# A retention and feed-forward block on one core: the loop over column chunks without a fixed slot, the next image's statistics in PSUM, and the values behind q

## The chip, the cores and the metric

The kernel runs on one core of a Trainium2 chip. The metric is the time on the device in microseconds. The kernel before takes 3702.35 us (median of 3 runs).

## The reference

The input x is [8, 80, 80, 256] in float32: 8 images of 80 x 80 tokens with 256 channels. Per image:

```
h = layer_norm(x) @ qkv_w + qkv_b;  q, k, v = split(h)          # 8 heads of 32 channels
out_h[h,w] = sum_H (q[h,w] . k[H,w]) * decay_h[head,h,H] * v[H,w]   # along columns
out_w[h,w] = sum_W (q[h,w] . k[h,W]) * decay_w[head,w,W] * v[h,W]   # along rows
x = x + ((out_h + out_w) * 0.5 @ proj_w + proj_b) * gamma
x = x + gelu(layer_norm(x) @ ffn_w1 + ffn_b1) @ ffn_w2 + ffn_b2
```

There is no softmax: scores are multiplied by a fixed decay and then by the values.

## The kernel before

An image's 6400 tokens are 25 strips of 256 tokens (STRIPS), two tiles of 128 each. The engines run their own instruction streams, written out by hand and tied by semaphores; each stream walks the same list of slots. An image has three stages.

**The QKV stage** (`a_slot`, slots 2 to 25) works strip by strip. TensorE transposes the normalised strip s + 1 (L565), and makes q, k and v of strip s with 12 matmuls each (`qk_products`, `v_product`; both by `split_product`, L573, which computes in fp32r with a high and a low part). ScalarE evicts q and k (L834), takes the high part of the transposed strip (L799) and normalises later strips (`normalise_first`, L803). VectorE evicts v with its bias into v_stage (`stage_v`, L1021), makes the low part (L1001) and the layer norm's mean and variance; SyncE writes v to DRAM, and loads it back in chunks with the tokens of a line on the partitions (`load_v`, L396). The products of a strip alternate between two PSUM banks: k of a strip waits until v of the strip before has been evicted, v until q has, the next q until k has.

**The retention** works on chunks of 5 lines (400 tokens) of one half of the heads: 4 combinations of half and direction, 16 chunks each, 64 in an image. For a chunk TensorE makes the scores (`scores`, L597: 20 products of 32 x 80, which the trace shows as 40 matmuls), VectorE multiplies them with the decay into probs (`products`, L1012, two instructions), TensorE multiplies with v (`values`, L609, again 40), and ScalarE stores the result (`store`, L820). Scores of a chunk wait for the products of the one before, whose banks they share; values wait for v's load, for the store of the chunk before, and for their own chunk's products. The first 13 chunks lie in the QKV stage: A_SCORES gives their slots (5, 7, 8, 10, 11, 13, 14, 16, 18, 19, 21, 22 and 24), and A_VALUES puts the values of a chunk one slot later. In slots 8, 11, 14, 19 and 22 there are both: values of one chunk and scores of the next. The chunks from 13 on run between the stages. Of these, chunks 16 to 47, the column direction, need copies of q and k in line order, by GpSimd (L491) and ScalarE (L826); TensorE runs them in a hardware loop of 8 iterations with 4 chunks each (`column_scores`, L626, `column_values`, L638). The other engines have them written out. From chunk 32 on, GpSimd also adds the two directions (L496).

**The last stage** (`c_slot`, slots 0 to 27) holds the last 16 chunks (12 of them in its slots 0 to 11), the output projection, the second layer norm and the feed-forward layer. In a slot s TensorE makes the projection of strip s (L573), transposes strip s - 2, makes the down product of strip s - 3 (L711) and the up product of strip s - 2 (L573). VectorE adds the projection to the input (L1042, `mid_done`), takes the low part of the transposed strip (L1001, `lo_done`), and makes the statistics for strip s: bn_stats (L930), bn_aggr (L934) and 1/sqrt by three Newton steps on tiny tiles (`chain_second`, L967 to L983), with the variance and the root in two columns each of PSUM bank 7, behind the 400 that scores use. GpSimd adds biases (L483) and makes low parts (L505, L524).

The start of the next image is put into this stage: at its slots 22 and 25 VectorE takes the moments of the next image's first two pairs of strips, and at slots 23 and 26 the chain for each (`chain_first`, L936 to L959). `chain_first` is the same calculation for up to four tiles, on tiles in SBUF (var_eps, neg_half, newton, rstd1), and it is the one that the QKV stage uses for all other pairs. At slot 24 TensorE transposes the next image's first strip (`transposes_first(b + 1, 0)`), behind a wait for the low part of strip 22 of its own image, from the same PSUM bank.

The loop on TensorE is opened in this way:

```
with nc.Fori(FIRST_COL // VBUF, LAST_PASS // VBUF, engines=bass.OrderedEngineSet([mybir.EngineType.PE]),
             head_slot={mybir.EngineType.PE: 0}) as four:
```

Of the kernel before, what the change touches and what calls it, by code (L numbers as in the profile page):

```python
# [6 lines left out]
ALU = mybir.AluOpType  # L7
# [3 lines left out]
I32 = mybir.dt.int32  # L11
# [4 lines left out]
EPS = 1e-5  # L16
# [14 lines left out]
def build(nc, x, decay_h, decay_w, qkv_w, qkv_b, proj_w, proj_b, ln1_g, ln1_b, ln2_g, ln2_b,  # L31
# [85 lines left out]
    with ExitStack() as ctx:  # L117
# [64 lines left out]
        var_eps2, root2 = bank[7][:, CH:CH + T], bank[7][:, CH + T:CH + 2 * T]  # L182
# [27 lines left out]
        def strip_no(b, s):  # L210
            return b * STRIPS + s
# [329 lines left out]
        def _(pe):  # L541
# [150 lines left out]
            def a_slot(b, s, first=False):  # L692
                if in_image(s + 1):
                    transposes_first(b, s + 1)
                if in_image(s):
                    qk_products(b, s, 0, first)
                    if s in A_SCORES:
                        scores(b, A_SCORES[s])
                    qk_products(b, s, 1, first)
                    if s in A_VALUES:  # L700
                        values(b, A_VALUES[s])
                    v_product(b, s, first)
# [65 lines left out]
            def image(b, more):  # L768
# [9 lines left out]
                with nc.Fori(FIRST_COL // VBUF, LAST_PASS // VBUF, engines=bass.OrderedEngineSet([mybir.EngineType.PE]),  # L778
                             head_slot={mybir.EngineType.PE: 0}) as four:
# [16 lines left out]
        def _(act):  # L796
# [41 lines left out]
            def a_slot(b, s):  # L838
# [4 lines left out]
                if in_image(s):  # L843
                    evict_qk(b, s, 0)
                for u in normed[:1]:
                    normalise_first(b, u)
# [4 lines left out]
                if s in A_VALUES:  # L851
                    store(b, A_VALUES[s])
# [66 lines left out]
        def _(dve):  # L919
# [40 lines left out]

            def chain_second(b, s):

                n = strip_no(b, s)
                mv, rstd, shift = mv2[:, s % 2], rstd2[:, s % 2], shift2[:, s % 2]
                nh, t, y = neg_half[:, 0:T], newton[:, 0:T], root2
                dve.wait_ge(mv2_done, (n + 1) * T)
                dve.tensor_scalar(var_eps2, mv[:, :, 1], EPS, None, ALU.add).then_inc(chain2_step, 1)  # L967
                dve.wait_ge(chain2_step, n * CHAIN2 + 1)
                dve.tensor_scalar(y.bitcast(I32), var_eps2.bitcast(I32), -0.5, RSQRT_SEED,
                                  ALU.mult, ALU.add).then_inc(chain2_step, 1)  # L970
                dve.tensor_scalar(nh, var_eps2, -0.5, None, ALU.mult).then_inc(chain2_step, 1)
                done = 3
                for _ in range(NEWTON_STEPS):
                    for step in (lambda: dve.tensor_tensor(t, y, nh, ALU.mult),
                                 lambda: dve.tensor_tensor(t, y, t, ALU.mult),
                                 lambda: dve.scalar_tensor_tensor(out=y, in0=t, scalar=1.5, in1=y,  # L976
                                                                  op0=ALU.add, op1=ALU.mult)):
                        dve.wait_ge(chain2_step, n * CHAIN2 + done)
                        step().then_inc(chain2_step, 1)
                        done += 1  # L980
                dve.wait_ge(chain2_step, n * CHAIN2 + done)
                dve.tensor_copy(rstd, y).then_inc(root_taken, 1)
                dve.scalar_tensor_tensor(out=shift, in0=mv[:, :, 0], scalar=-1.0, in1=y,  # L983
                                         op0=ALU.mult, op1=ALU.mult).then_inc(shift2_done, 1)
# [53 lines left out]
            def c_slot(b, s, more):  # L1038
# [30 lines left out]
                if more and s in (STRIPS - 2, STRIPS + 1):  # L1069
                    chain_first(b + 1, (s - (STRIPS - 2)) // 3)  # L1070
# [68 lines left out]
```

## Time and profile before

| | |
|---|---|
| median of 3 runs | 3702.35 us (3696.03 to 3709.52) |
| the profiled execution | 3699.76 us, its span 3698.0 us |
| mean granted TensorE clock | 0.983 of full |
| TensorE matmuls busy | 3526.4 us, 95% |
| TensorE weight loads busy | 3341.9 us, 90% |
| VectorE busy | 2602.4 us, 70% |
| ScalarE busy | 2149.7 us, 58% |
| GpSimd busy | 1777.0 us, 48% |

The busy times are shares of the whole span, over stages of different kinds. The idle time of an engine is put down to what ended it: a line of another engine that released a semaphore, a DMA, or "issue", which is time in which the engine waited for nothing that the profile shows. The granted clock is told as a share of full speed (2.4 GHz); its lower level is 0.5 (1.2 GHz).

### The profile page before, as it was taken

How to read it: one execution, taken by the hardware profiler on the slowest of the kernel's cores; microseconds unless marked ns; L12 is line 12 of the kernel's file. 1: busy time of each engine (PE TensorE's matmuls, PEld its weight loads, DVE VectorE, ACT ScalarE, POOL GpSimd, SP SyncE). 2: the span in 40 equal slices, each digit the busy share in tenths (PEclk: the TensorE clock that was granted, in tenths of full speed). 3: DMA queues.
4: the chain of work that ended last, by engine and by line, in shares of the span. 5: the costliest groups of instructions: out<-in, count | busy, mean ns of one | idle time of the engine just before them, and what ended most of it. 6: DMA issues, size and time to landing. Idle time of an engine off the chain costs nothing.

```text
span 3698.0 us, 144930 instructions
## 1 busy us (share of the span) xinstructions
PE 3526.4 (95%) x61812; PEld 3341.9 (90%) x61812; DVE 2602.4 (70%) x7799; ACT 2149.7 (58%) x4170; POOL 1777.0 (48%) x1518
## 2 busy tenths in 40 slices
PE   7989999899998999989999899998999989999899
PEld 7979999799997999979998799987999879998799
DVE  5687666776668766686666866668666686666865
ACT  4565665556556566565665656656565565655655
POOL 0067820678106781067810677106770167702677
PEclk9999999899999999999999999999999999999999
DMA  3332223322233223332233322333223332233321
GB/s 106 102 102 76 78 87 101 93 76 78 87 100 101 72 78 89 99 101 71 75 96 97 96 76 73 97 97 95 76 70 100 100 93 77 67 111 96 92 75 55
DMA packets 408940, 324.62 MB, mean 88 GB/s; under 512 B 27776, under 2 KB 387456, under 8 KB 408448
## 3 DMA queue, kind: packets, MB, share of 16 engines
q1 hardware_dynamic: 408448, 317.71, 29.4%
q8 instruction: 352, 5.77, 0.7%
q14 instruction: 140, 1.15, 0.1%
HBM read 212.75 MB, written 104.86 MB: 86 GB/s over the span
## 4 chain that ended last, share of the span: by engine, by line
PE 84%; DVE 10%; issue 2%; ACT 2%; SPq 0%; DMA 0%; POOL 0%; ACTq 0%; DVEq 0%; POOLq 0%
PE ps L573 45%; PE ps L711 16%; DVE probs L1012 5%; PE ps L597 5%; PE ps L609 5%; PE ps L638 5%; PE ps L565 5%; PE ps L626 4%; ACT img L820 2%; DVE bn L930 1%; DVE img L1042 1%; DVE rstd L952 0%; DVE newton L951 0%; ACT cols L826 0%; DVE ps L976 0%
## 5 line engine op out<-in xcount | busy, mean ns | idle before, releaser
L1012 DVE TENSOR_TENSOR probs<-ps,decay 80x800 f32<-80x800 f32 (+2 forms) x1024 | 960.0, 977 | 144.4 <-PE ps L626 82.1
L491 POOL COPY cols<-img 128x400 f32<-128x400 f32 x256 | 229.1, 899 | 1366.6 <-PE ps L573 1180.9
L524 POOL TENSOR_TENSOR act_t<-img,act_t 128x512 fp32r<-128x512 f32 x400 | 518.6, 1296 | 426.6 <-ACT act_t L899 408.8
L895 ACT ACTIVATE img<-ps,up_bias 128x256 f32<-128x256 f32 x800 | 332.3, 466 | 640.2 <-PE ps L573 639.8
L573 PE MATMUL ps<-h_t,w_qkv 128*128 128x256 f32 x4608 | 627.1, 288 | 2.2 <-DVE shared L1021 0.2
L711 PE MATMUL ps<-w_down,act_t 128*128 128x256 f32 x4800 | 623.2, 286 | 4.3 <-POOL act_t L524 4.3
L573 PE MATMUL ps<-h_t,w_up 128*128 128x256 f32 x4800 | 621.8, 287 | 1.7 <-DVE h_t L1001 1.7
L573 PEld LDWEIGHTS ps<-h_t,w_up 128*128 128x128 f32 x4800 | 602.2, 196 | 2.9 <-DVE h_t L1001 2.8
L711 PEld LDWEIGHTS ps<-w_down,act_t 128*128 128x128 f32 x4800 | 586.2, 191 | 13.8 <-ACT img L895 4.9
L573 PEld LDWEIGHTS ps<-h_t,w_qkv 128*128 128x128 f32 x4608 | 569.5, 190 | 14.6 <-issue 5.0
L834 ACT ACTIVATE img<-ps,qk_bias 128x256 f32<-128x256 f32 x800 | 333.9, 468 | 295.4 <-PE ps L573 295.4
L1001 DVE TENSOR_TENSOR h_t<-ps,h_t 128x512 fp32r<-128x512 f32 x392 | 270.8, 691 | 210.4 <-ACT h_t L799 208.3
L573 PE MATMUL ps<-w_proj,ret_t 128*128 128x256 f32 x2400 | 323.1, 284 | 6.8 <-POOL ret_t L505 6.8
L826 ACT ACTIVATE cols<-img 128x400 f32<-128x400 f32 x256 | 238.7, 933 | 136.1 <-PE ps L626 127.6
L573 PE MATMUL ps<-w_qkv,h_t 128*128 128x256 f32 x2304 | 316.9, 287 | 0.0
L573 PEld LDWEIGHTS ps<-w_proj,ret_t 128*128 128x128 f32 x2400 | 301.8, 192 | 10.1 <-POOL ret_t L505 8.2
L799 ACT ACTIVATE h_t<-ps 128x512 fp32r<-128x512 f32 x392 | 230.1, 587 | 136.2 <-PE ps L565 133.0
L573 PEld LDWEIGHTS ps<-w_qkv,h_t 128*128 128x128 f32 x2304 | 288.3, 191 | 11.4
L626 PE MATMUL ps<-cols 32*80 32x80 f32 x10240 | 267.0, 249 | 33.0 <-issue 21.7
L626 PEld LDWEIGHTS ps<-cols 32*80 32x80 f32 x10240 | 230.2, 158 | 71.2 <-issue 45.2
L1021 DVE TENSOR_TENSOR shared<-ps,v_bias 128x512 f32<-128x512 f32 x200 | 137.9, 690 | 211.6 <-PE ps L573 211.6
L1059 DVE TENSOR_TENSOR img<-ps,img 128x512 f32<-128x512 f32 x200 | 138.2, 691 | 196.7 <-PE ps L711 196.6
(81 smaller groups left out, 5265.6 us busy)
## 6 DMA issues: line engine op xcount, KB each, us to landing
v_own<-v_rows SPq DMA_DIRECT2D x432, 200.0 KB, 2.8
img<-in_x SPq DMA_DIRECT2D x232, 256.0 KB, 2.8
v_rows<-shared SPq DMA_DIRECT2D x400, 128.0 KB, 2.2
out<-img SPq DMA_DIRECT2D x200, 256.0 KB, 2.2
shared<-in_x SPq DMA_DIRECT2D x168, 256.0 KB, 3.0
shared<-v_rows SPq DMA_DIRECT2D x80, 200.0 KB, 2.5
img<-in_L_conv_ffn_w SPq DMA_DIRECT2D x2, 512.0 KB, 8.1
img<-in_L_conv_qkv_w SPq DMA_DIRECT2D x1, 768.0 KB, 6.1
```

The source lines that it names most:

```text
L491: pool.tensor_copy(by_line(cols[:, i % 2, j]), lines((q_img, k_img)[j], i)).then_inc(copied[ON_POOL], 1)
L524: pool.tensor_tensor(act_t[:, 1, ks], act_f[:, ks], act_t[:, 0, ks].bitcast(F32), ALU.subtract).then_inc(act_lo[half], 1)
L565: last = pe.transpose(t_bank[:, k * STRIP + t * P:k * STRIP + (t + 1) * P], x_norm[:, t, k * P:(k + 1) * P], ident[:, :])
L573: last = pe.matmul(o, left(a, k), right(c, k), start=(i == 0), stop=(i == len(terms) - 1))
L626: last = pe.matmul(bank[bank_of(FIRST_COL + j, e)][:H, l * W:(l + 1) * W], k[rows, l], q[rows, l], start=True, stop=True, skip_group_check ...
L711: last = pe.matmul(rot[1][:, t * C:(t + 1) * C], act_t[:, a, k, t * P:(t + 1) * P], w_down[:, c, k, :], start=(t == 0 and k == 0 and (a, c ...
L799: act.activation(h_of(phase, s)[:, 0], by_chunk_of_c(t_bank), ACT.Copy).then_inc(hi_done, 1)
L826: act.activation(by_line(cols[:, i % 2, j]), lines((q_img, k_img)[j], i), ACT.Copy).then_inc(copied[ON_ACT], 1)
L834: last = act.activation(dst[:, g, s * STRIP:(s + 1) * STRIP], src[:, g * STRIP:(g + 1) * STRIP], ACT.Identity, bias=qk_bias[:, j * KC + g: ...
L895: last = act.activation(act_f[:, k], rot[half][:, i * STRIP:(i + 1) * STRIP], ACT.Gelu, bias=up_bias[:, k:k + 1])
L1001: dve.tensor_tensor(h[:, 1], by_chunk_of_c(t_bank), h[:, 0].bitcast(F32), ALU.subtract).then_inc(lo_done, 1)
L1012: dve.tensor_tensor(probs[:, i % 2, heads].rearrange("p e (l n) -> p e l n", l=LINES), ps[:H, first:last + 1, 0:CH].rearrange("p e (l n) - ...
```

## The change

Three edits.

1. The loop over column chunks is opened with `pe.Fori`, on the same engine and with the same bounds and body, without head_slot.
2. The chains for the next image at slots 23 and 26 of the last stage are made by a new function, `chain_ahead`, which works as `chain_second` did, with variance and root in PSUM bank 7. Both call the common `chain_in_bank`. The root's column lies 2T behind the variance's in place of T, for up to four tiles. `chain_first` stays for all chains of the QKV stage.
3. In the QKV stage TensorE makes the values of a chunk directly behind q, ahead of the next chunk's scores and of k; before they stood between k and v. ScalarE's store of them moves from the end of its slot to behind the eviction of q.

```
-        var_eps2, root2 = bank[7][:, CH:CH + T], bank[7][:, CH + T:CH + 2 * T]
...
                 if in_image(s):
                     qk_products(b, s, 0, first)
+                    if s in A_VALUES:
+                        values(b, A_VALUES[s])
                     if s in A_SCORES:
                         scores(b, A_SCORES[s])
                     qk_products(b, s, 1, first)
-                    if s in A_VALUES:
-                        values(b, A_VALUES[s])
                     v_product(b, s, first)
...
-                with nc.Fori(FIRST_COL // VBUF, LAST_PASS // VBUF, engines=bass.OrderedEngineSet([mybir.EngineType.PE]),
-                             head_slot={mybir.EngineType.PE: 0}) as four:
+                with pe.Fori(FIRST_COL // VBUF, LAST_PASS // VBUF) as four:
...
                 if in_image(s):
                     evict_qk(b, s, 0)
+                if s in A_VALUES:
+                    store(b, A_VALUES[s])
                 for u in normed[:1]:
                     normalise_first(b, u)
                 if in_image(s):
                     evict_qk(b, s, 1)
                 for u in normed[1:]:
                     normalise_first(b, u)
-                if s in A_VALUES:
-                    store(b, A_VALUES[s])
...
+            def chain_in_bank(mv, rstd, shift, tiles, step, steps_before, done):
+
+                ve, y = bank[7][:, CH:CH + tiles], bank[7][:, CH + 2 * T:CH + 2 * T + tiles]
+                nh, t = neg_half[:, 0:tiles], newton[:, 0:tiles]
+                dve.tensor_scalar(ve, mv[:, 0:tiles, 1], EPS, None, ALU.add).then_inc(step, 1)
+                dve.wait_ge(step, steps_before + 1)
+                dve.tensor_scalar(y.bitcast(I32), ve.bitcast(I32), -0.5, RSQRT_SEED,
+                                  ALU.mult, ALU.add).then_inc(step, 1)
+                dve.tensor_scalar(nh, ve, -0.5, None, ALU.mult).then_inc(step, 1)
+                n = 3
+                for _ in range(NEWTON_STEPS):
+                    for op in (lambda: dve.tensor_tensor(t, y, nh, ALU.mult),
+                               lambda: dve.tensor_tensor(t, y, t, ALU.mult),
+                               lambda: dve.scalar_tensor_tensor(out=y, in0=t, scalar=1.5, in1=y,
+                                                                op0=ALU.add, op1=ALU.mult)):
+                        dve.wait_ge(step, steps_before + n)
+                        op().then_inc(step, 1)
+                        n += 1
+                dve.wait_ge(step, steps_before + n)
+                dve.tensor_copy(rstd[:, 0:tiles], y).then_inc(root_taken, 1)
+                dve.scalar_tensor_tensor(out=shift[:, 0:tiles], in0=mv[:, 0:tiles, 0], scalar=-1.0, in1=y,
+                                         op0=ALU.mult, op1=ALU.mult).then_inc(done, 1)
+
             def chain_second(b, s):
                 n = strip_no(b, s)
                 dve.wait_ge(mv2_done, (n + 1) * T)
+                chain_in_bank(mv2[:, s % 2], rstd2[:, s % 2], shift2[:, s % 2], T, chain2_step, n * CHAIN2, shift2_done)
+
+            def chain_ahead(b, p):
+
+                n, tiles = b * PAIRS1 + p, len(pair_strips(p)) * T
+                dve.wait_ge(mv1_done, tiles1(b, p))
+                chain_in_bank(mv1[:, p % 2], rstd1[:, p % 2], shift1[:, p % 2], tiles, chain1_step, n * CHAIN1, shift1_done)
...
                 if more and s in (STRIPS - 2, STRIPS + 1):
-                    chain_first(b + 1, (s - (STRIPS - 2)) // 3)
+                    chain_ahead(b + 1, (s - (STRIPS - 2)) // 3)
```

## Rows read from the trace of the kernel before

**Rows 1.** The page, part 1: busy time, share and instructions.

```profile
PE 3526.4 (95%) x61812; PEld 3341.9 (90%) x61812; DVE 2602.4 (70%) x7799; ACT 2149.7 (58%) x4170; POOL 1777.0 (48%) x1518
```

**Rows 2.** Windows of image 0: QKV stage, then the entry of the loop.

```profile
core 0: us, PE busy (x) PEld busy (x) DVE busy (x) ACT busy (x) POOL busy (x), PEclk, DMA share, GB/s
40.00:184.00 144.00, 143.71 (x1980) 137.42 (x1979) 95.43 (x303) 83.08 (x181) 0.00 (x0) 1.00 0.35 101
191.00:206.00 15.00, 12.16 (x360) 10.77 (x360) 8.51 (x9) 6.21 (x9) 6.38 (x7) 0.66 0.28 79
```

**Rows 3.** Timeline of TensorE, image 0: start us, us; first two iterations' heads.

```profile
193.84 0.96 PE L626 MATMUL ps<-cols 32*80 32x80 f32 x40 [2.91 <-issue]
...
204.88 1.26 PE L626 MATMUL ps<-cols 32*80 32x80 f32 x40
```

**Rows 4.** Window: the last seven iterations of image 7's loop.

```profile
3404.10:3460.32 56.22, 50.60 (x2244) 43.03 (x2245) 52.31 (x57) 42.34 (x55) 41.32 (x42) 1.00 0.42 121
```

**Rows 5.** Groups by form: VectorE's two products of a chunk between the stages.

```profile
L1012 DVE TENSOR_TENSOR probs<-ps,decay 80x1200 f32<-80x1200 f32 x312 | 434.8, 1394 | 0.0
...
L1012 DVE TENSOR_TENSOR probs<-ps,decay 80x400 f32<-80x400 f32 x312 | 178.0, 571 | 106.0 <-PE ps L626 82.1 <-PE ps L597 18.5
```

**Rows 6.** Windows: the loops of the eight images, entry wait included.

```profile
646.36:722.72 76.36, 68.95 (x2565) 59.51 (x2566) 60.18 (x65) 48.56 (x62) 47.14 (x47) 0.82 0.37 104
...
sum 567.24, PE 500.82 PEld 429.32 DVE 480.05 ACT 385.28 POOL 374.53; mean PE 62.60 PEld 53.67 DVE 60.01 ACT 48.16 POOL 46.82
```

**Rows 7.** Waits: who waited for whom, total us, times, longest.

```profile
PE ps L626 <- issue: 21.7, 15, 3.0
...
PE ps L565 <- DVE h_t L1001: 14.9, 7, 2.1
...
PE ps L609 <- issue: 5.5, 8, 1.0
...
PE ps L597 <- issue: 2.8, 8, 0.5
```

**Rows 8.** The page, part 3: packets of TensorE's instructions, MB, share.

```profile
q8 instruction: 352, 5.77, 0.7%
```

**Rows 9.** DMA queues from 206 to 260 us, complete.

```profile
q1 hardware_dynamic: 3994, 6.56, 41.7%
q14 instruction: 1, 0.01, 0.0%
```

**Rows 10.** Timeline of VectorE, image 1, slot 23 of the last stage.

```profile
929.38 1.25 DVE L946 TENSOR_SCALAR rstd<-var_eps 128x4 int32<-128x4 int32 x1
...
930.86 1.15 DVE L951 TENSOR_TENSOR newton<-newton,neg_half 128x4 f32<-128x4 f32 x1
932.05 1.22 DVE L952 SCALAR_TENSOR_TENSOR rstd<-newton,rstd 128x4 f32<-128x4 f32 x1
```

**Rows 11.** Line L976 of chain_second: duration ns, min/median/max.

```profile
L976 DVE SCALAR_TENSOR_TENSOR ps<-newton,ps x600: 165/166/166, 276.7 to 3674.2; 128x2 f32<-128x2 f32 x150
```

**Rows 12.** Windows: 6 us behind slot 24's wait, in images 0 and 1.

```profile
473.40:479.40 6.00, 3.87 (x34) 3.89 (x34) 5.40 (x24) 4.24 (x9) 0.12 (x1) 1.00 0.14 46
935.99:941.99 6.00, 6.00 (x38) 6.00 (x39) 4.00 (x20) 3.59 (x9) 0.72 (x1) 0.72 0.14 46
```

**Rows 13.** Timeline of TensorE in the QKV stage, image 0.

```profile
96.12 1.69 PE L573 MATMUL ps<-h_t,w_qkv 128*128 128x256 f32 x12
97.66 1.60 PE L573 MATMUL ps<-w_qkv,h_t 128*128 128x256 f32 x12
...
101.06 0.96 PE L597 MATMUL ps<-img 32*80 32x80 f32 x40
101.94 1.69 PE L573 MATMUL ps<-h_t,w_qkv 128*128 128x256 f32 x12
103.56 0.90 PE L609 MATMUL ps<-probs,v_own 80*32 80x80 f32 x40
```

**Rows 14.** Timeline of SyncE's queue: the load of v for those values.

```profile
96.60 0.40 SPq L396 DMA_DIRECT2D v_own<-v_rows  x1
```

**Rows 15.** Line L396, loads of v: us from issue to landing.

```profile
DMA to landing us min/median/max: 2.4/2.8/6.2
```

More of the change, by code:

```diff
@@ L961, in chain_second @@
             def chain_second(b, s):
                 n = strip_no(b, s)
-                mv, rstd, shift = mv2[:, s % 2], rstd2[:, s % 2], shift2[:, s % 2]
-                nh, t, y = neg_half[:, 0:T], newton[:, 0:T], root2
                 dve.wait_ge(mv2_done, (n + 1) * T)
[L967 to L984, printed above, removed]
+                chain_in_bank(mv2[:, s % 2], rstd2[:, s % 2], shift2[:, s % 2], T, chain2_step, n * CHAIN2, shift2_done)
[3 more added lines that the diff above has]
+                chain_in_bank(mv1[:, p % 2], rstd1[:, p % 2], shift1[:, p % 2], tiles, chain1_step, n * CHAIN1, shift1_done)
```

## The prediction

> **What bounds the kernel now.** I read the page first: TensorE is busy for 3526.4 of 3698.0 us [rows 1], so about 170 us of idle time and whatever the clock takes are all that an edit of the order can win. Then windows by stage, to see where that lies. In the QKV stage TensorE is busy for 143.71 of 144 us at full clock; the stretch in which it enters its loop over the column chunks, 15 us long, has it busy for 12.16 us at a mean granted clock of 0.66 [rows 2]. The timeline shows why: 2.91 us of idle time stand ahead of the loop's first matmul, released by "issue", that is by nothing another engine does, and the loop's second iteration begins 11.04 us after the first [rows 3]. An undisturbed loop is seen in the last image: its last seven iterations take 56.22 us at clock 1.00 [rows 4], 8.03 each. VectorE's pace is close to that: a chunk's two products take 1.394 + 0.571 = 1.965 us, the four chunks of an iteration 7.86 [rows 5]. So the loop is bound by VectorE, and TensorE has hardly anything with which to catch up after a stall.
>
> The eight loops, from the end of the last matmul ahead of each, take 567.24 us together, image 1 the longest with 76.36 us at clock 0.82 [rows 6]. Without entry loss each would take 7.86 + 56.22 = 64.08 us, together 512.6. **The entry costs 54.6 us**, some 20 of it idle (the issue waits ahead of L626 are 21.7 us in 15 waits, the longest 3.0 [rows 7]; with some 0.2 us for each of the seven that are no entries, 20.3 are left for the eight that are), the rest a clock at its lower level of 1.2 GHz.
>
> The third loss lies at strip 24 of the last stage, where TensorE waits seven times, 14.9 us in all, for L1001 of VectorE [rows 7]. VectorE is late because of chain_first for the next image: its L946, L951 and L952 (of four columns, all operands in SBUF, beside GpSimd's work) take 1.25, 1.15 and 1.22 us there [rows 10]. The same steps of chain_second, with one operand in PSUM, never take over 0.166 us in 600 instances [rows 11], most of which lie beside GpSimd's work. After five of the seven waits TensorE then runs at 0.72 of its clock for 6 us, after the other two at 1.00 (one of either kind is shown) [rows 12].
>
> **The change, part by part.**
>
> *The loop without head_slot.* It removes the alignment and the branch over the padding; body, waits and order stay. The head is then reached in sequence. The whole excess of 54.6 us goes, and instead boundaries of blocks are crossed in the first iteration, in fast code of 80 instructions per microsecond. Their price is seen just behind the loop, where the same kind of code runs straight: two crossings per image, 5.5 us and 2.8 us in eight waits each [rows 7], so 0.52 us on average. How many? Counted in the program, an image is 11,217 TensorE instructions and the first head is the 4,690th, so the heads fall on places 82, 35, 0, 209, 162, 115, 68 and 21 of a block; the body of about 665 holds two boundaries, or three where the head lies past place 103 (images 3, 4, 5): 19 in all. Bounds of a crossing: nothing (hidden under VectorE's pace) to 1.0 us (the longest). I take the later one of the pair, 5.5 / 8 = 0.69 us, since it too has a whole block of fast code ahead of it: 19 x 0.69 = 13.1 us. **Gain 54.6 - 13.1 = 41.5 us.** This assumes that the clock stays at full level, as it does across the two crossings behind the loop. The Trainium skill ("Runtime: NRT & Kernel Launch", section "Instruction fetch mechanics") calls the cost of crossing a block "mostly hidden"; by that the 19 crossings would cost nothing and the sum would be 13.1 us better, but the waits in mid-group behind the loop speak against it.
>
> *chain_ahead in bank 7.* Fourteen calls, seven at strip 23 and seven at 26. It adds one copy of about 0.16 us, and no step has two SBUF operands any more. The first call loses 1.25 + 1.15 + 1.22 - 3 x 0.17 = 3.1 us, and L1001 behind it is done that much earlier; the wait was 2.13 us. What is late next? The scaled strip (ScalarE's normalise for the next image) starts with the same chain and moves ahead with it, and the down product, 24 matmuls, covers the rest. So the wait goes entirely: 14.9 us, and with it the lower clock behind five of them, (1 - 0.72) x 6 = 1.7 us each, 8.4 us. The second call finds GpSimd idle and nobody waiting: nothing. Bank 7 has no scores at strips 23 and 26 (the last are at strip 11), so nothing new is waited for. **Gain 23.3 us**; bounds 0 (something else is late by as much) to 25. The later column of the scratch in chain_second changes nothing.
>
> *The values behind q.* The number of matmuls stays. A full-array group of 12 that is followed by small ones takes 1.62 us to the next start (101.94 to 103.56), one followed by its like 1.54 (96.12 to 97.66) [rows 13]. Values and scores fall into the same slot five times an image (strips 8, 11, 14, 19, 22); putting them side by side removes one such change: 40 x 0.08 = **3.2 us**. In the other slots only the place changes. Waits: values need the products of the slot before and so do the scores that already stand at that place without a wait; v's load has less lead. A typical one is issued at 96.60 and used at 103.56, in future 2.5 us sooner, at 101.06 [rows 13, 14]; loads land after 2.4 to 6.2 us, median 2.8 [rows 15]. So 4.46 us of lead cover nearly all, and a few may come late by tenths: 0 to 2 us in all, taken as 0. On SyncE nothing is reordered. On ScalarE the store now stands ahead of normalise_first and of the eviction of k, and waits for the values at most 0.9 us; behind it is queued the eviction of k, whose bank is next needed by the next strip's q, 2 us and more later. Nothing for GpSimd. Bounds of this part: -2 to +4 us.
>
> **Sum.** 41.5 + 23.3 + 3.2 = 68.0 us off the profiled execution's 3699.76 us (span 3698.0): 3631.8. That execution is 0.07% under the median of the runs, 3702.35, so for the median **3634 us**, 1.8% faster.
>
> **Rivals.**
>
> *The clock still falls at the entry* (for: waits for VectorE's products stand ahead of the loop already, and the crossings add to them; against: the two crossings behind each loop have not lowered it by themselves). Then only idle time is saved, 20.3 - 13.1 = 7.2 us in place of 41.5, and the result is 3668.
>
> *The chain's gain is taken by another wait at strip 24* (ScalarE's normalise or the proj product's sum being late by itself). 23.3 us less: 3657.
>
> *Crossings are free*, as with slack against VectorE: 3621.
>
> *The resident window is too small, slower.* The trace shows that at least four blocks stay (the loop's three and the prefetched next). If it is exactly four, the four-block bodies of images 3, 4, 5 throw out their own head, and each of 21 back edges waits for it as the entry does now, 2.5 us, with three crossings of 0.69 us behind it: 4.6 us each, 97 us, and 3731 in place of 3634; more if the clock falls too. It decides from the first loop whose head lies past place 103. Against: nothing in the trace shows a limit. The Trainium skill speaks on both sides: the section named above gives TensorE 128 KiB, eight blocks, but also says that a taken branch "whose target isn't in the current 2-page window" forces a fetch; the three-block bodies without any fetch contradict two pages.
>
> *The change doesn't do what it says*: the loader could still move a head that lies within a few places of a boundary (image 2); one image, 6 us. It is within the range.
>
> **Chances.** The forecast 0.60, crossings free 0.08, clock falls 0.14, chain's gain taken 0.09, window too small 0.07, rest 0.02. The range 3614 to 3668 takes in the first four with their bounds and the spread of the runs, some 7 us to each side. A measurement can tell about 0.3%, 11 us, from no change. Faster by more: 0.91; within: 0.02; slower: 0.07.
>
> **What would show it.** The idle time ahead of L626 at each entry should fall from over 2 us to under 0.3, with short waits by issue of 0.3 to 1.0 us in mid-group of the first iteration; the eight loops should sum to about 525 us at clock 1.00; instruction packets still about 350. L1001 should release no wait at strip 24, and chain_ahead's steps should take under 0.2 us. In the QKV stage values should start directly behind q, without idle time ahead. Wrong would be: a clock of 0.66 at the entries (first rival), instruction packets in the loops of images 3 to 5 (the slower one), or a wait of 2 us at strip 24 with another releaser.

## The result and the profile after

The changed kernel takes **3672.6 us** (median of 4 runs, 3671.04 to 3674.99) beside 3699.19 us for the kernel before in the same session (4 runs, 3694.45 to 3709.52): ratio 0.9924, 95% interval 0.9906 to 0.9943. It is faster by 27 us, where 68 were forecast, and lies above the range. The profiled execution took 3672.76 us, its span 3671.0 at a mean granted clock of 0.981. The page after, parts 1 and 3, answers to [rows 1, 8]:

```profile
span 3671.0 us, 144936 instructions
...
PE 3522.3 (96%) x61812; PEld 3342.0 (91%) x61812; DVE 2587.0 (70%) x7813; ACT 2158.4 (59%) x4170; POOL 1778.1 (48%) x1518
...
q8 instruction: 351, 5.75, 0.7%
```

As many matmuls, and as many packets of instructions but for one. The mean clock did not rise (0.983 before), although the forecast wanted the loops at full clock. So the first view to read is the same windows by stage in both traces, cut at the same instructions: the loops from the end of the last matmul ahead of each to the loop's last; the QKV stage and the last stage meet at the start of the image's last down product. Of before, first the QKV stages, then the last stages (its loops are in [rows 6]):

```profile
sum 1223.24, PE 1187.21 PEld 1127.87 DVE 818.41 ACT 664.44 POOL 14.20; mean PE 148.40 PEld 140.98 DVE 102.30 ACT 83.06 POOL 1.77
...
sum 1903.93, PE 1838.05 PEld 1784.58 DVE 1303.25 ACT 1099.98 POOL 1388.31; mean PE 229.76 PEld 223.07 DVE 162.91 ACT 137.50 POOL 173.54
```

Of after, in the same order:

```profile
sum 1217.55, PE 1179.35 PEld 1125.49 DVE 823.17 ACT 672.76 POOL 14.13; mean PE 147.42 PEld 140.69 DVE 102.90 ACT 84.09 POOL 1.77
...
sum 1881.70, PE 1834.82 PEld 1782.06 DVE 1284.25 ACT 1099.77 POOL 1388.52; mean PE 229.35 PEld 222.76 DVE 160.53 ACT 137.47 POOL 173.56
```

And the eight loops of after, three of them (columns as in [rows 2]) and their sum:

```profile
188.75:262.41 73.66, 66.67 (x2564) 57.16 (x2565) 60.11 (x65) 48.32 (x62) 47.18 (x47) 0.86 0.38 108
646.67:719.19 72.52, 64.80 (x2564) 55.61 (x2565) 60.02 (x65) 48.34 (x62) 46.93 (x47) 0.88 0.39 111
1101.00:1167.44 66.44, 58.33 (x2564) 49.44 (x2565) 59.90 (x65) 47.89 (x62) 46.70 (x47) 1.00 0.41 118
...
sum 568.16, PE 507.88 PEld 434.33 DVE 478.92 ACT 385.90 POOL 375.42; mean PE 63.48 PEld 54.29 DVE 59.87 ACT 48.24 POOL 46.93
```

Before to after: the QKV stage 5.7 us shorter, the last stage 22.2 shorter, **the loops 0.9 longer** (567.24 to 568.16), together the 27.0 by which the spans differ. The whole miss lies in the loops. Images 2 and 6 are nearly as short as forecast (66.44 and 67.25 us at clock 1.00, where 64.08 + 13.1 / 8 = 65.7 had been the forecast's mean); the other six average 72.4 us at clock 0.86 to 0.90. What happens at an entry is seen on the timeline of TensorE, image 0:

```profile
188.72 0.96 PE L625 MATMUL ps<-cols 32*80 32x80 f32 x40
189.88 0.47 PE L637 MATMUL ps<-probs,shared 80*32 80x80 f32 x13 [0.20 <-DVE probs L1019]
191.27 0.74 PE L637 MATMUL ps<-probs,shared 80*32 80x80 f32 x27 [0.92 <-issue]
...
193.78 0.53 PE L625 MATMUL ps<-cols 32*80 32x80 f32 x16
195.40 0.67 PE L625 MATMUL ps<-cols 32*80 32x80 f32 x24 [1.10 <-issue]
196.00 1.54 PE L637 MATMUL ps<-probs,v_own 80*32 80x80 f32 x40
```

The 2.91 us ahead of the loop [rows 3] are gone. In their place are two stalls in mid-group, 0.92 and 1.10 us. From 191.27 to 195.40 lie 27 + 40 + 40 + 16 = 123 matmuls, with their loads 246 instructions: one block. TensorE uses it up in 3.0 us and gets the next 4.13 us after it entered it. Then the clock falls: values take 1.54 us in place of 0.90, and stay so for 20.5 us. The clock's records show it at its lower level for 13.7 to 20.5 us in six of the eight loops; before it was all eight, for 6.8 to 13.7 us in seven and 27.3 in image 1 [rows 6]. Together that is 106.0 us after and 95.4 before. Who waited for whom, in total us, times, longest, of TensorE in after:

```profile
PE ps L625 <- issue: 7.5, 13, 1.6
...
PE ps L637 <- issue: 3.8, 4, 1.7
PE ps L637 <- DMA shared<-v_rows: 3.5, 2, 2.2
...
PE ps L608 <- DMA v_own<-v_rows: 2.4, 5, 0.7
...
PE ps L572 <- DVE h_t L1008: 1.0, 4, 0.2
```

The waits by issue in the loops are 11.3 us (7.5 + 3.8), where the forecast had 13.1, and the entries' 21.7 are gone [rows 7]. One more stall of the same kind is put down to VectorE: in image 5 TensorE waits 1.50 us at 2462.22, although the products it needs ended at 2460.83 and its first load of the group ran at 2460.89; a block's boundary lies there. A new one of 3.5 us stands at the loop's first values, for the v of chunk 15 (images 1 and 6; 2.20 us at 649.80). The wait at strip 24 for the low part, 14.9 us in [rows 7], is gone.

The step at strip 24, image 0:

```profile
473.67 3.11 PE L710 MATMUL ps<-w_down,act_t 128*128 128x256 f32 x24
476.62 0.60 PE L564 MATMUL ps<-ident,img 128*128 128x128 f32 x4
476.98 3.11 PE L572 MATMUL ps<-h_t,w_up 128*128 128x256 f32 x24
```

The transposes follow the down product without a gap, and the up product follows them. VectorE's steps of four columns, groups by form, now with one operand in bank 7:

```profile
L972 DVE SCALAR_TENSOR_TENSOR ps<-newton,ps 128x4 f32<-128x4 f32 x42 | 7.0, 166 | 1.5
L971 DVE TENSOR_TENSOR newton<-ps,newton 128x4 f32<-128x4 f32 x42 | 6.8, 162 | 1.5
```

166 and 162 ns beside the 1.22 and 1.15 us of [rows 10], on average over all 42, the ones beside GpSimd's work included. It was GpSimd's work and not the place in SBUF alone that made the steps slow. The same line of the kernel before has a median of 161 ns, as most of its instances lie in the QKV stage, where GpSimd is hardly busy:

```profile
L951 DVE TENSOR_TENSOR newton<-newton,neg_half x312: 160/161/1149, 7.0 to 3369.7; 128x4 f32<-128x4 f32 x144, 128x2 f32<-128x2 f32 x12
```

And in [rows 10] L951 and L952 end at 932.01 and 933.27 us, just behind GpSimd's operations of the same moment, which end at 931.99 and 933.24. The Trainium skill ("SBUF — State Buffer", section "Who interferes with whom") describes a port pair that VectorE and GpSimd share under an exclusive lock, and says that a VectorE instruction with two SBUF inputs contends for it with a GpSimd instruction that reads SBUF. This trace agrees, with 1.15 us against 0.162.

### The profile page after: what moved, and what is told of

Read it like the earlier page. It is cut to its first block, busy times and chain, and to the rows that moved or that the text cites. A ratio compares the mean times of both kernels' runs of the same rounds, so it can differ in the third digit from the quotient of the medians.

```text
span 3671.0 us, 144936 instructions
## 1 busy us (share of the span) xinstructions
PE 3522.3 (96%) x61812; PEld 3342.0 (91%) x61812; DVE 2587.0 (70%) x7813; ACT 2158.4 (59%) x4170; POOL 1778.1 (48%) x1518
## 3 DMA queue, kind: packets, MB, share of 16 engines
q14 instruction: 140, 1.15, 0.1%
## 4 chain that ended last, share of the span: by engine, by line
PE 85%; DVE 8%; ACT 3%; issue 2%; DMA 1%; POOL 1%; SPq 0%; ACTq 0%; DVEq 0%; POOLq 0%
PE ps L572 45%; PE ps L710 16%; PE ps L637 5%; PE ps L596 5%; PE ps L608 5%; DVE probs L1019 5%; PE ps L564 5%; PE ps L625 4%; ACT img L818 2%; DVE bn L928 1%; ACT cols L824 0%; DMA v_own<-v_rows 0%; DVE shared L1028 0%; DVE img L1049 0%; SPq L467 0%
## 5 line engine op out<-in xcount | busy, mean ns | idle before, releaser
L572 PE MATMUL ps<-h_t,w_qkv 128*128 128x256 f32 x4608 | 641.7, 289 | 2.4 <-DVE shared L1028 1.1
L710 PE MATMUL ps<-w_down,act_t 128*128 128x256 f32 x4800 | 623.1, 286 | 4.3 <-POOL act_t L523 4.3
L572 PE MATMUL ps<-h_t,w_up 128*128 128x256 f32 x4800 | 614.4, 285 | 1.0 <-DVE h_t L1008 1.0
L710 PEld LDWEIGHTS ps<-w_down,act_t 128*128 128x128 f32 x4800 | 585.9, 191 | 13.8 <-ACT img L893 4.9
L572 PEld LDWEIGHTS ps<-h_t,w_up 128*128 128x128 f32 x4800 | 594.6, 193 | 2.3 <-DVE h_t L1008 2.0
L572 PEld LDWEIGHTS ps<-h_t,w_qkv 128*128 128x128 f32 x4608 | 572.3, 190 | 21.2 <-issue 5.2
L572 PE MATMUL ps<-w_proj,ret_t 128*128 128x256 f32 x2400 | 327.6, 287 | 8.2 <-POOL ret_t L504 8.2
L572 PEld LDWEIGHTS ps<-w_proj,ret_t 128*128 128x128 f32 x2400 | 305.9, 194 | 12.0 <-POOL ret_t L504 10.7
L572 PE MATMUL ps<-w_qkv,h_t 128*128 128x256 f32 x2304 | 307.8, 283 | 0.0
L572 PEld LDWEIGHTS ps<-w_qkv,h_t 128*128 128x128 f32 x2304 | 290.3, 192 | 0.0
```

The source lines that it names most:

```text
L572: last = pe.matmul(o, left(a, k), right(c, k), start=(i == 0), stop=(i == len(terms) - 1))
L710: last = pe.matmul(rot[1][:, t * C:(t + 1) * C], act_t[:, a, k, t * P:(t + 1) * P], w_down[:, c, k, :], start=(t == 0 and k == 0 and (a, c ...
```

## The experiments

Sixteen kernels ran. Ratios are to the kernel before on the same chip; sums of stages and counts of loops with a lower clock are from one profiled execution each. e1 to e4 ran on one chip, e5 to e8 on another, e9 to e12 and e13 to e16 on two more.

### One part of the change at a time

**e1_loop_only**: the kernel before with edit 1 alone.

```
-                with nc.Fori(FIRST_COL // VBUF, LAST_PASS // VBUF, engines=bass.OrderedEngineSet([mybir.EngineType.PE]),
-                             head_slot={mybir.EngineType.PE: 0}) as four:
+                with pe.Fori(FIRST_COL // VBUF, LAST_PASS // VBUF) as four:
```

> The kernel before with the loop edit alone. Theory (dense code outruns the fetch): a block of instructions arrives about 4.2 us after the one before it was entered, and dense code uses one up in 3.1, so the straight entry pays 1 to 1.6 us at each crossing in place of 2.0 to 3.0 us once, and the clock falls in both: 3700 us, within 8 of the kernel before. Rival (another edit ate the loop's gain): 3658.

Measured: 3700.35 us, ratio 0.9991 (0.9972 to 1.0009). Loops 573.5 us. The loop edit alone is worth nothing that these runs can tell, at most 0.3%.

**e2_chain_only**: the kernel before with edit 2 alone (in the changed kernel, head_slot, the old place of values and the old place of the store are put back).

> The kernel before with the chains for the next image in bank 7, and nothing else. Both theories: 23 us less than before, with no wait for the low part at strip 24 and no fall of the clock behind it. If less than 15, the trace after was read wrongly.

Measured: 3673.16 us, ratio 0.994 (0.9923 to 0.9956), 0.6% or 22 us by the ratio and 27 between the medians. Its last stages, to be held against the 1903.93 of before:

```profile
sum 1880.94, PE 1830.78 PEld 1778.39 DVE 1283.57 ACT 1099.79 POOL 1388.00; mean PE 228.85 PEld 222.30 DVE 160.45 ACT 137.47 POOL 173.50
```

23.0 us less. Nearly all of the change's gain is this edit's.

**e3_values_only**: the kernel before with edit 3 alone.

```
                     qk_products(b, s, 0, first)
+                    if s in A_VALUES:
+                        values(b, A_VALUES[s])
                     if s in A_SCORES:
                         scores(b, A_SCORES[s])
                     qk_products(b, s, 1, first)
-                    if s in A_VALUES:
-                        values(b, A_VALUES[s])
```

(and the store on ScalarE behind the eviction of q, as in the change).

> The kernel before with the values behind q, and nothing else. Theory: 3 us less than before (1 to 4). Rival (this edit ate the loop's gain by late loads of v): 20 to 35 us more.

Measured: 3698.43 us, ratio 0.9999 (0.9987 to 1.0011). Yet its QKV stages are shorter:

```profile
sum 1214.29, PE 1178.97 PEld 1125.07 DVE 821.37 ACT 672.71 POOL 14.21; mean PE 147.37 PEld 140.63 DVE 102.67 ACT 84.09 POOL 1.78
```

9.0 us less than before's 1223.24. The loops of the same execution took 577.3 us, 10 more than before's, and ate it. This edit changes no instruction of the loops. That it was the bad luck of one execution is unlikely: the ratio rests on 11 runs, and 9 us (0.24%) lie outside its interval. e4 beside e2 looks alike: its QKV stages are shorter (1214.25 us against 1221.80), its loops longer (567.5 against 561.4), and the medians are the same. Why the loops lose what the stage ahead of them gains was not found.

**e4_no_loop_edit**: the changed kernel with head_slot put back, edits 2 and 3 together.

> The changed kernel with the loop opened as before, with head_slot. Theory: the same as the changed kernel within 8 us, some 27 us less than before. Rival (the loop edit gained and something else lost it): 40 us more than the changed kernel.

Measured: 3673.2 us, ratio 0.994 (0.9921 to 0.9958). Loops 567.5 us, as before and as after. e1 says that opening the loop in sequence gives nothing. e4 agrees when it is held against the change's 0.9924, but the change was not run on e4's chip, and its repeat on a third chip, e13 below, gave 0.9893, outside e4's interval. So the loop edit is worth 0 on e1's evidence, and what it is worth beside the other two edits is known only to some 17 us.

### Why the loops stay long

**e5_pairs**: fewer instructions for the same columns. Lines 0 and 1 of a chunk are done by one matmul of 160 columns, and lines 2 and 3 by another. This leaves out the odd lines' own k and v: they use those of the even line. 12 matmuls in place of 20, so the code is only 0.6 as dense.

```
-                for l in range(LINES):
+                for l, m in ((0, 2), (2, 4), (4, 5)):
...
-                                         k[rows, l], q[rows, l], start=True, stop=True, skip_group_check=True)
+                                         k[rows, l], q[rows, l * W:m * W], start=True, stop=True, skip_group_check=True)
```

> The changed kernel with 12 matmuls in place of 20 for scores and for values inside the loop, two lines at a time over the same number of columns, so that odd lines use the even line's k and v: the work of TensorE is the same, its instructions are 0.6 of it. Theory (dense code outruns the fetch): a block now lasts over 5 us, no wait by issue is left in the loop, the clock stays at full level in most images, and the time is 35 to 55 us under the changed kernel. Rival (the late load of chunk 15's v lowers the clock): loops as long as now in most images, under 10 us less. Rival (small matmuls with VectorE's waits lower the clock by themselves): the same.

Measured: 3654.25 us, ratio 0.9879 (0.9857 to 0.9902), loops 545.9 us. Waits by issue in the loops are 2.5 us in all, and seven of eight loops run at full clock in 63.0 to 64.8 us, which is the 64.08 of the forecast without any crossing. By the medians the kernel is only 18 us under the change, not the 35 to 55 expected, and the eighth loop is the reason. Windows of images 5 and 4, then the timeline of image 4's entry:

```profile
2458.80:2522.58 63.78, 56.87 (x1540) 47.17 (x1541) 60.06 (x65) 47.73 (x62) 46.52 (x47) 1.00 0.42 123
1974.31:2073.44 99.13, 97.63 (x1541) 76.86 (x1540) 60.99 (x65) 49.02 (x62) 47.20 (x47) 0.51 0.27 79
```

```profile
1976.69 0.37 PE L625 MATMUL ps<-cols 32*80 32x80 f32 x5 [1.45 <-issue]
1977.02 1.56 PE L637 MATMUL ps<-probs,shared 80*32 80x160 f32 x24
```

One stall of 1.45 us in mid-group, and the same matmuls run at clock 0.51 to the loop's end: TensorE is busy for 97.63 of the 99.13 us and cannot catch up. One of the four runs took 3756.15 us, 100 above the others, at a mean clock of 0.944 beside their 0.980 to 0.982, as if more loops had stayed there; it was not profiled, and the ratio leaves it out. So a stall of 1.45 us can be enough, and what it costs can be many times its own length. It is not always enough: in image 0 of the same execution TensorE waited 1.89 us for chunk 15's v at the same stretch, and the clock stayed.

**e6_early_load**: the v of chunk 15 loaded early, so that no load is late at the loop's first values. It leaves out that chunk's own rows: it loads chunk 14's.

```
-    EARLY_LOADS = [i for i in range(RING_FIRST, CHUNKS) if last_strip_of(i) < STRIPS - 1]
+    EARLY_LOADS = list(range(RING_FIRST, CHUNKS))
...
+                if i == CHUNKS - 1:
+                    src = v_img[slice((i - 1) * LINES, i * LINES)].rearrange("l p c -> p l c")
```

> The changed kernel with chunk 15's v taken from chunk 14's rows and loaded with those of chunks 13 and 14, so that it doesn't wait for the last strip's v. Theory: the waits of 2.2 and 1.3 us for that load in two images go, crossings stay, and the clock falls in most images as now: 0 to 10 us less than the changed kernel. Rival (the late load lowers the clock): 25 us less or more.

Measured: 3658.98 us, ratio 0.9892 (0.9866 to 0.9918), loops 556.1 us, no wait for a load, and the clock still falls in six of eight. The late load costs its 3.5 us and possibly a few more, and the clock falls without it. It can lower the clock all the same, as e8 shows below.

### Where the head lies in its block

If the stalls come from blocks that arrive late, the place of the head decides when the first one comes. TensorE's stream is aligned once per image, at the start of the QKV stage, where matmuls are long and a branch over padding costs nothing that is seen; the count from there to the head is fixed, so the head falls on the same place in every image. One line, here for place 54 (offset 88 gives 147, 37 gives 96, 227 gives 30):

```
             def image(b, more):
+                pe.addr_align(256, offset=251, max_nops=0)
                 for s in range(2, STRIPS):
                     a_slot(b, s)
```

**e7_head_54** and **e8_head_147**: places that occur in the changed kernel, 54 in image 2 (clock stayed) and 147 in image 0 (clock fell).

> The changed kernel with the loop's head at place 54 of a block in every image, by an alignment at the beginning of each image's QKV stage, where code is slow. In the changed kernel this was image 2's place, whose clock did not fall. If the place decides: loops of 66 to 67 us in most images, some 30 us less than the changed kernel. If chance and the latency of the fetch decide: clock falls in half or more of the images, 0 to 15 us less.

> The same with the head at place 147 (image 0's), where the body lies in four blocks. Crossings fall 109, 365 and 621 instructions behind the head: loops as image 0's, 73 us, and 5 to 15 us more than the changed kernel. No instruction packet beyond the first pass, as the blocks stay resident.

Measured: 54 gives 3637.57 us, ratio 0.9833 (0.9804 to 0.9861), and 147 gives 3670.21, ratio 0.9934 (0.9913 to 0.9955); the change itself was 0.9924. Two loops of e7, and the sum:

```profile
188.61:254.18 65.57, 58.31 (x2564) 49.39 (x2565) 59.89 (x65) 47.88 (x62) 46.83 (x47) 1.00 0.41 117
...
3327.01:3401.72 74.71, 66.67 (x2564) 57.24 (x2565) 60.10 (x65) 48.40 (x62) 47.19 (x47) 0.86 0.37 108
...
sum 544.89, PE 483.95 PEld 411.76 DVE 479.42 ACT 384.30 POOL 375.15; mean PE 60.49 PEld 51.47 DVE 59.93 ACT 48.04 POOL 46.89
```

The clock falls in three loops of eight. In e8 it falls in five, and the load of chunk 15's v keeps TensorE waiting in six images:

```profile
PE ps L637 <- DMA shared<-v_rows: 10.7, 6, 2.4
```

All five falls of e8 begin within 2 us of the end of such a wait, of 1.74 to 2.35 us; the sixth wait, 1.19 us, and crossings of up to 1.14 us in three images left the clock alone. So the 33 us by which e8's median lies above e7's (12.6 between the profiled executions) may not be a price of crossings alone: moving the boundaries also moves the moment at which the loop is reached and with it the wait for v, and no run tells the two apart. e8 was expected to be 5 to 15 us slower than the change; by the ratios it is the same (0.9934, 0.9924).

Place 54 does not take the stalls away. TensorE of e7 at the entry of image 1:

```profile
638.34 0.53 PE L625 MATMUL ps<-cols 32*80 32x80 f32 x16
640.33 1.03 PE L625 MATMUL ps<-cols 32*80 32x80 f32 x24 [1.46 <-issue]
641.28 1.56 PE L637 MATMUL ps<-probs,v_own 80*32 80x80 f32 x40
```

The stall stands behind 96 matmuls, some 200 instructions, which is 256 - 54. In image 0 of the same run the same place passed with 0.3 us lost within a group (1.28 us in place of 0.96), the next boundary with a stall of 0.91, and the clock stayed.

**e9_head_54_thin**: as e7, with only one line of five loaded of the v of chunks 16 to 47 (the other four lines' values are left out), so that far less is moved by DMA beside the fetch.

> The kernel with the head at place 54, and the loop's v loads (chunks 16 to 47) of one line in place of five, a fifth of their bytes. If traffic of these loads delays the instruction packets: stalls at the crossings of 0.4 us or less in all images, no fall of the clock, loops of 65 us, 10 us less than the kernel with the head at 54. If the fetch is slow by itself: stalls of about 1 us at both crossings and two or three falls as now, the same time within 6 us.

Measured: 3633.09 us, ratio 0.9821 (0.9792 to 0.9851), loops 537.7 us; stalls of 0.3 to 1.2 us remain at the same places. It is not told apart from e7. A block is slow to come by itself, not for the sake of these loads. Most of its time is not transfer either: in image 0 of the changed kernel TensorE's packets begin at 188.64, 192.72 and 196.74 us and each moves for 1.2 to 1.4 us of the 4.1 between them; the blocks of the first two can be used at 191.27 and 195.40, 1.4 us behind the packet's end.

**e10_slot_96** and **e11_head_96**: the head at place 96, once by head_slot 96 (a branch directly ahead of the loop), once by alignment at the stage's start (no branch there).

> The changed kernel with head_slot at 96. In images 1 to 7 the code ahead ends at place 49, so the branch stays within a block that is there already; in image 0 it goes to the next block. If the wait at the entry is the distance since the last crossing and not the branch: no entry wait in images 1 to 7, some 2 us in image 0; first stall inside the loop longer than with the straight entry (47 instructions fewer to cover it, 1.3 to 2 us), 3660 to 3680 us. If the branch itself costs: 2 to 3 us at all eight entries.

> The head at place 96 in every image, by alignment in slow code: crossings at about 160 and 416 in place of 202 and 458, and the one ahead of the loop's head before VectorE's two waits. If only the number of crossings in dense code matters (two as at 54): the same as with 54, 3638, within 10 us.

Measured: 3659.46 us, ratio 0.9884 (0.9849 to 0.9919), and 3652.17, ratio 0.9868 (0.9836 to 0.99): the same within their intervals. With head_slot 96 the wait ahead of the first matmul is 2.79 us in image 0, but 0.25 to 0.29 us in images 1 to 7, and there the stall comes 160 instructions later; the timeline of TensorE, image 1:

```profile
648.04 0.96 PE L625 MATMUL ps<-cols 32*80 32x80 f32 x40 [0.29 <-issue]
648.93 0.89 PE L637 MATMUL ps<-probs,shared 80*32 80x80 f32 x37
651.11 0.42 PE L637 MATMUL ps<-probs,shared 80*32 80x80 f32 x3 [1.29 <-issue]
```

So the branch costs 0.3 us. The 2 to 3 us of the kernel before were never the branch's: they were the rest of a block's fetch, with the head at the first place of a block that could not have come sooner. I had expected e11 to be as good as 54, within 10 us; it is 15 us slower, on another chip. Its clock fell in six loops, for 6.8 to 23.9 us, 78.5 in all.

**e12_head_30**: the head at place 30.

> The head at place 30: crossings at 226 and 482, and the one at 30 ahead of the head follows 256 dense instructions with one of VectorE's waits among them, so it costs something too, 0.5 us, where place 54 costs nothing there. If the sum of the stalls matters: 5 to 15 us more than with 54.

Measured: 3646.31 us, ratio 0.9867 (0.9833 to 0.9901). Its profiled execution has the shortest loops of all, 532.1 us, but 1222.4 us in the QKV stage, 6 more than e7, and 1881.1 in the last stage, 4 more. Moving the boundaries for the loop moves them in the other stages too.

### Repeats on one chip

**e13_after_again**, **e14_head_54_again**, **e15_head_30_again**: the changed kernel, e7 and e12 once more. **e16_head_54_values_old**: e7 with edit 3 undone.

> The changed kernel again, beside the two places on the same chip. Theory (place decides): 3672 us, 30 us or more over the kernel with the head at 54. Rival (the chip or the day decides): within 10 us of it.

> The head at place 54 again. Theory: 3638 us within 6, clock falls in the loops of three images or fewer.

> The head at place 30 again. Theory: 3640 to 3650 us. If its lower number of falls in the profiled execution (two) is the rule: 3640 or less.

> Place 54, the chains in bank 7, and the values between k and v as before the change. If the values' edit is worth the 3 us of its spared transitions: 3 us more than place 54 with it. If late loads of v take them back at the loop's entry and in the QKV stage: the same within 2 us, or less.

| kernel | median us | ratio (95%) | loops | QKV stage | last stage |
|---|---|---|---|---|---|
| e13, the change | 3658.56 | 0.9893 (0.9875 to 0.9911) | 563.0 | 1218.9 | 1881.0 |
| e14, head at 54 | 3640.34 | 0.9829 (0.9808 to 0.985) | 549.6 | 1218.1 | 1874.0 |
| e15, head at 30 | 3649.35 | 0.9862 (0.984 to 0.9884) | 541.1 | 1223.1 | 1883.3 |
| e16, head at 54, values as before | 3651.71 | 0.9862 (0.984 to 0.9883) | 550.5 | 1223.9 | 1874.8 |

The head at 54 beats the change by 18 us here, clear of both intervals, where theory had wanted 30 or more. It is the best version found: the head at 30 is 9 us slower in both pairs (e12 beside e7, on different chips, and e15 beside e14), though the intervals overlap. The clock falls in four loops of e14 and in five of e15, more than the three or fewer and the two expected. The table shows that the loops are only part of it. Of the 21.2 us between the profiled executions of e13 and e14, 13.4 lie in the loops and 7.0 in the last stage. Against e15, e14's loops are even 8.5 us longer, and its lead is 5.0 us of QKV stage and 9.3 of last stage. Why the last stage is shorter with the head at 54 was not looked into.

The change itself came out at 0.9924 and 0.9893 on two chips, 14 us apart by the medians, with intervals that hardly touch. Differences of that size between kernels of different chips are not told apart here. e16 prices edit 3 where the loops are alike: 5.8 us of QKV stage (1223.94 against 1218.13), 11 by the medians, whose intervals overlap a little.

## Why the prediction was right or wrong

**Loop: wrong, and with it the sum.** The step that failed is "the whole excess of 54.6 us goes", with its assumption "that the clock stays at full level". The loops still exceed 512.6 us, by 55.6. With the two loops that kept the clock as a measure (66.85 us on average), an estimate is that 8 x (66.85 - 64.08) = 22.2 us of it are stalls and the late load, and 33.4 us are the clock in the other six. Of before's excess the forecast had counted 20.3 as idle and so 34.3 as clock. Both halves came back under new names. The rival "the clock still falls at the entry" was the one that happened, and its 3668 is 5 us from the median, partly by luck: it had the loops 7.2 us shorter through less idle time, and they were 0.9 longer. TensorE's idle time in them did shrink, from 66.4 to 60.3 us, but at the lower clock, which now lasted 106.0 us in place of 95.4, its work took 7.1 us more; the values' edit gained 2.5 us more than forecast and hid a part.

The argument against that rival was the weak one: the crossings behind the loop leave the clock alone. At those [rows 7] the stalls are 0.5 us on average and 1.0 at most; ahead of and in the loop's first iteration they are 0.5 to 1.7 us. Size is not the whole of it, as image 2's stalls of 1.07 and 0.63 us left the clock alone.

**The price of a crossing** was a term mis-sized: 19 of 0.69 us each were forecast, and ten stalls are seen, of 0.54 to 1.72 us, 1.14 on average with the one put down to VectorE; the first in a loop takes 0.8 to 1.7. The sum by issue, 11.3 us, is near the 13.1 all the same, because at the lower clock TensorE is slower than the fetch and the later crossings are covered: no stall over 0.2 us follows a fall in these six loops. Their count was off by places as well: the heads lie 54 to 65 places further on than counted (147, 100, 54, 8, 218, 172, 126 and 80 by where the stalls stand), so four bodies span four blocks, and not three. Left out was a cover lost: the loop is reached 2 to 3 us earlier, and chunk 15's v is late in two images, 3.5 us; e6, with that load early, has no such wait.

**"Crossings are free"** is refuted. "Mostly hidden", as the Trainium skill has it ("Runtime: NRT & Kernel Launch", section "Instruction fetch mechanics"), agrees with this trace where the full array is used: among TensorE's waits there is none by issue ahead of a matmul of L572 or L710. It does not for the small matmuls of the loop, where the crossing at 195.40 cost 1.10 us, and the clock fell behind it; there the measurement decides.

**"The resident window is too small"** is refuted too. The DMA queues from 205 to 262 us, image 0, whose body spans four blocks:

```profile
q1 hardware_dynamic: 4074, 6.42, 38.8%
q8 instruction: 1, 0.02, 0.1%
q14 instruction: 1, 0.01, 0.1%
```

One packet of TensorE's queue (q8) in seven iterations, once; 21 back edges' worth were the rival's. Four blocks and the next one stay together.

**Chain: right.** 23.3 us forecast, 22.2 in the change's last stage and 23.0 in e2's, with the wait, its releaser and the steps' length as forecast.

**Values: right in kind, too small.** Forecast 3.2 us, measured 5.7 in the change, 9.0 in e3 and 5.8 in e16 against e14. The term mis-sized is one spared transition at 0.08 us. A double slot of after:

```profile
79.07 0.60 PE L564 MATMUL ps<-ident,shared 128*128 128x128 f32 x4
79.42 1.67 PE L572 MATMUL ps<-h_t,w_qkv 128*128 128x256 f32 x12
81.02 0.90 PE L608 MATMUL ps<-probs,v_own 80*32 80x80 f32 x40
81.85 0.96 PE L596 MATMUL ps<-img 32*80 32x80 f32 x40
82.73 1.70 PE L572 MATMUL ps<-h_t,w_qkv 128*128 128x256 f32 x12
84.27 1.60 PE L572 MATMUL ps<-w_qkv,h_t 128*128 128x256 f32 x12
85.71 0.60 PE L564 MATMUL ps<-ident,shared 128*128 128x128 f32 x4
```

It takes 85.71 - 79.07 = 6.64 us; the same slot of before:

```profile
80.68 0.60 PE L565 MATMUL ps<-ident,shared 128*128 128x128 f32 x4
...
87.52 0.60 PE L565 MATMUL ps<-ident,shared 128*128 128x128 f32 x4
```

6.84 us. 0.20 us are spared, and 40 x 0.20 = 8. A change between full-array and small matmuls costs on both of its ends, k here 1.54 in place of 1.62, and v 1.44 to the transposes in place of 1.54. In the change some 3 us of this are given back (1217.55 against e3's 1214.29 and e4's 1214.25). It is not the loop's entry in sequence as such, as e8 is entered in sequence too and has 1214.72. In the change's stage values wait 2.4 us for v, where e3, e4 and e8 have 0.2 each, and 0.7 us by issue stand ahead of image 3's last values, at 1549.60. The forecast had taken late loads of v as 0, within bounds of 0 to 2. By the medians this edit alone gave nothing clear (e3).

## What to carry to other kernels

Before pricing a stall on TensorE, look at the granted clock right behind it in every instance: the idle time is the smaller part, and removing a wait is worth little while another of the same size stands near it. Straight code of small matmuls runs faster than its instructions arrive, so choose where block boundaries fall by aligning once in a slow stage ahead, and look at what the moved boundaries do to the other stages. Judge one edit by its own stage's sum as well as by the total when another stage scatters by as much as the edit is worth.

## What the runs showed of the hardware

- Between two stalls at neighbouring block boundaries lie 3.8 to 4.9 us in the changed kernel (4.13 in image 0, 4.94 in image 3) and 3.6 to 4.2 with four fifths of the v loads taken away (e9). The loop's small matmuls use a block of 256 instructions up in 3.0 us.
- Behind a stall of about 1 to 2.4 us in dense small matmuls the clock can fall, for 13.7 to 20.5 us in the changed kernel and for 3.4 to 30.7 in e8, and in e5 one of 1.45 us was followed by 112.6 us at the lower level, past the end of a 99 us loop. Open: why one image falls and another doesn't. Stalls of 0.9 and 0.9 us were followed by a fall in one image (e9, image 5), and 1.3 and 0.6 us at the same place in another were not (e7, image 5), nor were 1.4 and 0.9 (e12, image 1). None of these runs tells this apart.
- Tiny VectorE operations take 0.16 us with one operand in PSUM, 0.16 to 0.17 us with all in SBUF in the QKV stage, where GpSimd is hardly busy, and 1.15 to 1.25 us with all in SBUF beside GpSimd's work.
- A change between full-array and small matmuls costs TensorE 0.08 to 0.10 us at each end. A taken branch ahead of the loop, to a block that has arrived, costs 0.25 to 0.29 us (e10).
